# Graph attention on one core: scores in one group, attend by column tiles, logits earlier on VectorE

**Trace summary.** The page is one execution under the profiler, slowest core; times in us unless marked ns, Lnnn a source line. Parts: engine busy times, 40 slices in busy tenths (PEclk is TensorE's granted clock), DMA queues, the critical chain, the costliest instruction groups (busy, mean ns, idle before and its releaser), DMA issues.

```text
span 634.2 us, 18239 instructions
## 1 busy us (share of the span) xinstructions
PE 583.5 (92%) x6336; PEld 525.1 (83%) x6336; DVE 549.5 (87%) x809; ACT 467.8 (74%) x1868; POOL 176.7 (28%) x233
## 2 busy tenths in 40 slices
PE   5899999999999999999999999999999999999983
PEld 5788888889888889888889888889888889888962
DVE  4878898998898998898998898998898998898884
ACT  4587778777778777778777778777778777778772
POOL 1103233133233133233133233133233133233233
PEclk9999999999999999999999999999999999999985
DMA  7300222210222210222210222210222220211101
GB/s 245 117 18 18 84 84 83 83 62 21 83 83 83 83 58 24 83 83 83 83 59 23 83 83 83 83 59 24 83 83 83 83 63 20 83 58 51 52 26 50
DMA packets 32415, 44.18 MB, mean 70 GB/s; under 512 B 2320, under 2 KB 28304, under 8 KB 32400
## 3 DMA queue, kind: packets, MB, share of 16 engines
q1 hardware_dynamic: 32304, 43.98, 21.7%
q0 software_dynamic: 96, 0.00, 0.0%
HBM read 31.40 MB, written 12.58 MB: 69 GB/s over the span
## 4 chain that ended last, share of the span: by engine, by line
PE 51%; DVE 31%; issue 13%; ACT 2%; DMA 1%; DVEq 1%; SPq 0%; POOL 0%; POOLq 0%
PE ps_proj L293 17%; PE ps_proj L290 11%; PE ps_score L251 8%; DVE logits L469 8%; DVE neg_max L476 8%; PE ps_attT L269 6%; PE ps_score L229 6%; DVE xT_hi L446 6%; DVE probsT L485 3%; PE ps_att L240 3%; DVE normed L518 2%; DVE mask_pos L455 1%; DVE inv_sum L498 1%; ACT probs L350 1%; DMA w_raw<-in_wk 1%
## 5 line engine op out<-in xcount | busy, mean ns | idle before, releaser
L350 ACT ACTIVATE probs<-logits,neg_max 128x128 f32<-128x128 f32 x768 | 298.9, 393 | 0.1
L290 PE MATMUL ps_proj<-xT_hi,w_hi 128*128 128x256 f32 x576 | 173.6, 301 | 6.5 <-DVE w_lo L438 5.8
L290 PE MATMUL ps_proj<-xT_hi,w_lo 128*128 128x256 f32 x576 | 162.6, 282 | 0.0
L290 PE MATMUL ps_proj<-xT_lo,w_hi 128*128 128x256 f32 x576 | 162.5, 282 | 0.0
L350 ACT ACTIVATION_READ_ACCUMULATOR probs<-logits,neg_max 128x1 f32 x768 | 146.7, 191 | 0.0
L251 PE MATMUL ps_score<-ident,probs 128*128 128x128 f32 x768 | 97.4, 277 | 33.0 <-DVE logits L469 30.6
L469 DVE TENSOR_TENSOR logits<-ps_score,mask 128x1536 f32<-128x1536 f32 x64 | 112.3, 1754 | 8.3 <-PE ps_score L229 7.8
L476 DVE TENSOR_REDUCE neg_max<-logits 128x6 f32<-128x768 f32 x128 | 119.0, 931 | 0.0
L290 PEld LDWEIGHTS ps_proj<-xT_hi,w_hi 128*128 128x128 f32 x576 | 109.2, 190 | 10.8 <-DVE xT_lo L448 5.7
L251 PEld LDWEIGHTS ps_score<-ident,probs 128*128 128x128 f32 x768 | 84.7, 141 | 39.7 <-issue 34.2
L595 POOL TENSOR_TENSOR var_eps<-mean_var,eps 128x1 f32<-128x1 f32 x64 | 12.1, 190 | 354.0 <-DVE mean_var L544 354.0
(11 more groups left out here) (36 smaller groups left out, 763.6 us busy)
## 6 DMA issues: line engine op xcount, KB each, us to landing
xT_raw<-in_xT SPq DMA_DIRECT2D x32, 384.0 KB, 3.7
x_nat<-in_x SPq DMA_DIRECT2D x32, 384.0 KB, 3.4
out<-normed SPq DMA_DIRECT2D x32, 384.0 KB, 2.7
adj_raw<-in_adj SPq DMA_DIRECT2D x32, 128.0 KB, 3.2
w_raw<-in_wq SPq DMA_DIRECT2D x3, 192.0 KB, 3.7
w_raw<-in_wk SPq DMA_DIRECT2D x3, 192.0 KB, 6.3
w_raw<-in_wv SPq DMA_DIRECT2D x3, 192.0 KB, 6.4
bv_row<-in_bv SPq DMA_DIRECT2D x1, 192.0 KB, 5.6
```

The lines of the kernel that those rows point to most:

```text
L290: mm = pe.matmul(ps_proj[:, u % 2, 0:W2], w_half[:, u // C, c, m * P:(m + 1) * P], x_half[par][:, c, :], start=(n == 0), stop=(n == 3 * C ...
L350: e = act.activation(probs[t][:, j, c, :], logits[t][:, j, c, :], ACT.Exp, bias=neg_max[t][:, i:i + 1], accum_out=row_sum[(2 * par + s - b ...
```

**Starting point.**

| what | value |
|---|---|
| time, three runs | 636.31, 634.92, 637.1 us (median 636.31) |
| span of the profiled execution (its own time is not recorded apart from it) | 634.2 us |
| TensorE matmul busy | 583.5 us, 92% |
| VectorE busy | 549.5 us, 87% |
| ScalarE busy | 467.8 us, 74% |
| GpSimd busy | 176.7 us, 28% |
| mean granted TensorE clock | 0.987 |
| chain that ended last | TensorE 51%, VectorE 31%, issue 13% |

**Computes.**

```python
q, k, v = heads(x @ Wq + bq), heads(x @ Wk + bk), heads(x @ Wv + bv)
scores = einsum('bhqd,bhkd->bhqk', q, k) / sqrt(32) + beta * adj
scores = where(adj > 0, scores, -9e15)
probs = softmax(scores, axis=-1)
out = layernorm(x + einsum('bhqk,bhkd->bhqd', probs, v))
```

**Patch.** TensorE's scores of a graph, chunks 0, 1 and 2, become one group of 24 matmuls at the start of the slot. Attend goes through the four heads of a chunk, and so through all four column tiles, in turn, instead of two heads of every chunk and then the other two; it waits for both halves of `probsT` before its first matmul. On VectorE the logits come ahead of the first copy of v and of the split of x, and statistics and the first maximum come ahead of the second copy of v and of the split.

```diff
--- before.py
+++ after.py
@@ -213,23 +213,21 @@
 
         @block.tensor
         def _(pe):
-            def scores(p, par, s, chunks):
-
-                if chunks[0] == 0:
-                    if graph_exists(p, s, 2):
-                        pe.wait_ge(probsT_a, 2 * p + s - 1)
-                        pe.wait_ge(probsT_b, 2 * p + s - 1)
-                    elif graph_exists(p, s, 1):
-                        pe.wait_ge(logits_ready, 2 * p + s)
-                for c in chunks:
-                    if s == 0:
-                        pe.wait_ge(qk_copied, 6 * p + 4 + c)
+            def scores(p, par, s):
+
+                if graph_exists(p, s, 2):
+                    pe.wait_ge(probsT_a, 2 * p + s - 1)
+                    pe.wait_ge(probsT_b, 2 * p + s - 1)
+                elif graph_exists(p, s, 1):
+                    pe.wait_ge(logits_ready, 2 * p + s)
+                if s == 0:
+                    pe.wait_ge(qk_copied, 6 * p + 6)
+                for c in range(C):
                     for j in range(J):
                         rows = slice(HD * j, HD * j + HD)
                         mm = pe.matmul(ps_score[:, j, c * N:(c + 1) * N], qT[par][rows, c, s * N:(s + 1) * N],
                                        kT[par][rows, c, s * N:(s + 1) * N], start=True, stop=True)
-                if chunks[-1] == C - 1:
-                    mm.then_inc(scores_done, 1)
+                mm.then_inc(scores_done, 1)
 
             def turn_back(p, par, s):
 
@@ -261,10 +259,9 @@
                 if s:
                     pe.wait_ge(v_copied, 2 * p + 2)
                 v_of = v[par] if s else v[1 - par]
-                for half in range(2):
-                    if half == 1:
-                        pe.wait_ge(probsT_b, 2 * p + s)
-                    for c, j in ((c, half * J // 2 + j) for c in range(C) for j in range(J // 2)):
+                pe.wait_ge(probsT_b, 2 * p + s)
+                for c in range(C):
+                    for j in range(J):
                         h = J * c + j
                         mm = pe.matmul(ps_attT[HD * j:HD * j + HD, c * N:(c + 1) * N],
                                        v_of[:, 1 - s, h * HD:(h + 1) * HD], probsT[1 - s][:, j, c, :],
@@ -306,10 +303,8 @@
             def slot(p, par, s):
 
                 if graph_exists(p, s, 0):
-                    scores(p, par, s, (0,))
+                    scores(p, par, s)
                 unit(p, par, s, 0)
-                if graph_exists(p, s, 0):
-                    scores(p, par, s, (1, 2))
                 if graph_exists(p, s, 2):
                     turn_back(p, par, s)
                 unit(p, par, s, 1)
@@ -524,18 +519,18 @@
                 if graph_exists(p, s, 4):
                     stored = quad - 1 if not isinstance(p, int) or p >= 4 else None
                     normalize(p, par, s, stored)
+                if graph_exists(p, s, 0):
+                    make_logits(p, par, s)
                 if s == 0 and pair_exists(p):
                     copy_v(p, par, 0)
+                if graph_exists(p, s, 3):
+                    statistics(p, s)
+                if graph_exists(p, s, 0):
+                    make_max(p, s, 0)
+                if s == 0 and pair_exists(p):
+                    copy_v(p, par, 1)
                 if s == 1 and pair_exists(p + 2):
                     split_x(p + 2, par, quad + 2)
-                if graph_exists(p, s, 0):
-                    make_logits(p, par, s)
-                if graph_exists(p, s, 3):
-                    statistics(p, s)
-                if s == 0 and pair_exists(p):
-                    copy_v(p, par, 1)
-                if graph_exists(p, s, 0):
-                    make_max(p, s, 0)
                 if graph_exists(p, s, 3):
                     dve.wait_ge(stats_ready, 2 * p + s - 2)
                 if graph_exists(p, s, 0) and graph_exists(p, s, 1):
```

**Outcome.** Change in run time: -8.1%.

The changed kernel takes 584.16 us (median of four runs, 583.64 to 584.4) against 636.19 us before (also four): a ratio of 0.9186, 95% interval 0.9171 to 0.9201.

A forecast was written before the change was run, and what follows sets the result against it. The prediction took TensorE, 92% busy, as the bound before and after. Its terms, 1.0 + 0.2 - 0.2 = 1.0 us a pair, gave about 33 us over 32 pairs: 636.3 - 33 = 603 us, range 592 to 621.

The forecast's parts named there:

- TensorE stall at turning the probabilities: Odd slot: TensorE waits there for logits made after the split of x; logits first removes about 1.0 us a pair.
- the cast meet GpSimd's addition: VectorE's cast to xT_hi overlaps GpSimd's addition of y, 1.36 us against 0.55; behind the logits some 0.8 us comes back.
- TensorE stay the bound: Whole pair: with some 0.8 us of VectorE time back, TensorE still sets the end; otherwise gain near 0.4 us a pair.
- the order of the four column tiles: Attend on TensorE: going through four column tiles in turn was counted as nothing.
- scores in one group: TensorE's scores: one of two entries saved, each with 0.2 to 0.25 us idle; counted 0.1 per graph, 0.2 a pair.
- strongest way to the other side: Late v copies delay projections, attend waits for VectorE's copy: 0.6 us lost in each of 64 graphs, 642 us; slower chance 0.08.
- attend's wait for both halves: Attend's start on TensorE: waiting for both halves of probsT costs about 0.1 us per graph, 0.2 a pair.
- The first term: Odd slot: the 1.0 us a pair gained when TensorE's wait for the logits at turning goes.
- the other two: TensorE, per pair: 0.2 us saved by scores in one group, 0.2 us lost by attend waiting for both probsT halves.

**Why the kernel became faster, and why the prediction came out too high.**

A pair of graphs has an even slot (its first graph) and an odd slot (its second), and falls into two stretches: from VectorE's copy of the turned probabilities in the even slot to attend in the odd slot, and from there to the next even copy.

Main cause of the measured outcome (636.2 to 584.2 us): in the first stretch VectorE's work was the bound (busy 9.98 of 10.51 us, and by the chain it held the stretch up to the logits), and the new order shortens it by 1.13 us a pair (10.51 to 9.38 us). The split of x no longer stands ahead of the logits, so VectorE's 0.43 us of waiting before its copy of `probsT` goes, and the cast in the split no longer meets GpSimd's addition of y (1.36 to 0.55 us). Beside it TensorE's own orders take 0.63 us off the other stretch (8.51 to 7.88 us), where TensorE is busy throughout. Together that is 1.76 us a pair, about 53 us over 30 pairs; 52 were measured.

The parts do not simply add. VectorE's order by itself gave 633.5 us and TensorE's by itself 624.0 us, 3 and 13 us off where both together give 52. But VectorE's order has two parts of opposite sign while the scores come in two groups: moving only the split of x behind the logits, in the odd slot, everything else as before, took 611.1 us, 25 us off; the logits ahead of the copy of v, in the even slot, put on top of that, took 22 us back.

The prediction's steps, one by one:

- It had TensorE stall at turning the probabilities, 1.0 us a pair, and that stall go. The stall goes: 30.6 us of waits became 1.4. That the stretch then became 1.13 us shorter, near the 1.0, is in part luck: TensorE's idle time there fell only from 1.03 to 0.58 us, since a wait of attend for VectorE's copy came in its place, and the rest is work that TensorE no longer has in it (busy 9.48 to 8.80 us).
- It had the cast meet GpSimd's addition, and gain some 0.8 us behind the logits. Right, and shown apart from the change: with that addition alone held back until the split was done, all orders as before, the cast took 0.55 us and the kernel 613.7 us. The Trainium skill ("SBUF — State Buffer", section "Who interferes with whom") says that VectorE and GpSimd share a port pair, which a cast can want, and that the second to start waits until the first has finished. The trace agrees but for 0.13 us: the addition began at 309.55 and ended at 310.64, the cast began at 309.70 and ended at 311.06, that is 0.42 us behind the addition's end, where a cast alone takes 0.55.
- It had TensorE stay the bound. Half wrong. It is in the stretch that ends with the even slot's copy, where it is busy for 7.88 of 7.88 us; in the other VectorE is, with 9.28 of 9.38 us, and attend waits 0.45 us for its copy there. That wait is why what TensorE saves counts once a pair and not twice.
- It counted the order of the four column tiles as nothing. This is the first step that failed: attend's 24 matmuls took 0.79 us instead of 1.03, and with the old order of heads alone the changed kernel took 593.0 us, 8.9 us more, near the 7.5 us of 0.24 us once a pair and far from the 15 of twice. The Trainium skill ("TensorE: Matmul & The Clock Gate", section "Part 3: Packing small matmuls — row/col tiling") says that matmuls on distinct column tiles run at the same time; four in turn against two in turn fits it, though the 24 took 1.3 times less time and not half.
- It had scores in one group save 0.1 us per graph, a part of the price of an entry. This is the second step that failed, in two ways. On TensorE it was mis-sized: of the 0.63 us, attend has 0.24, which leaves 0.39 a pair, in one of its two slots, for the scores. By the chain the 24 scores take 0.88 us there instead of 0.43 + 0.66, and the turning back of the attention, which no longer comes right behind scores, 0.33 instead of 0.48: 0.36 of the 0.39. And with VectorE's new order in place it is not mainly TensorE's saving: one group has the scores done a projection earlier, so VectorE can start the logits at once (its waits for scores fell from 51.8 us with VectorE's order alone to 1.6 us) and then copy v before TensorE wants that accumulator. With the scores put back in two groups, all else as changed, the kernel took 635.7 us: while the even slot keeps its new order, the whole 52 us hang on it.
- Its strongest way to the other side was that late copies of v hold up the next projections. The mechanism is real. With VectorE's order alone projections waited for v in 31 pairs (12.8 us on the matmuls), and moving only the split, without the even slot's new order, gave 611.1 us against 633.5. It did not come about in the change, because there the logits, and so v, come early.
- It had attend's wait for both halves cost 0.1 us per graph. Too small where VectorE runs late: 16.0 us in 31 waits, about 0.5 us a pair. Only part of it is a price of the new wait, since VectorE sets that stretch anyway.

Taken together, the sum had 1.0 + 0.2 - 0.2 = 1.0 us a pair. The first term is 1.13 when the stretch is measured; the other two, in place of cancelling, are 0.63, and that, some 19 us over the pairs, is nearly the whole difference between the 603 us forecast and the 584 measured.

Left open: what the new order in the even slot (logits ahead of the copy of v) is worth once the scores come as one group, and what attend's joint wait costs by itself, were not run.

**What to carry to other kernels.**

An order on one engine is worth what its inputs allow: in the odd slot logits put ahead of the split gained 25 us by themselves, while in the even slot logits put ahead of the copy of v lost 22 as long as the scores came late. The move of the producer that looks like a saving of 0.1 us can decide over the whole effect, so a two-engine change is to be costed as one schedule and not as a sum of its parts. Where one operation shows two durations far apart, look for what runs on another engine at that moment; here one wait on GpSimd, with nothing else changed, was worth 23 us. And price each stretch between two handovers by the engine that sets it, since a saving counts only in the stretches where its engine is the bound. The changed kernel has a second such collision left: in the even slot VectorE's normalization takes 1.33 us while GpSimd adds `bv` to x, and 0.47 in the odd slot, where it starts ahead of GpSimd's addition; but TensorE sets that stretch and VectorE idles 1.13 us before its copy there, so nothing was to be gained from it yet (read from the trace, not run).

**What the runs showed of the hardware.**

- 24 matmuls of attend (128 rows, 32 columns each) took 1.03 us with two column tiles in alternation and 0.79 us with four in turn, about 43 and 33 ns each.
- Ahead of the scores, which use 32 rows, TensorE's weight loads stood idle: 0.20 us behind attend's matmuls of 32 columns, 0.25 us behind the even slot's projections of 384 columns (20.3 us in 94 such times before; 13.3 us in 63 after, when all scores come behind attend). Behind the odd slot's projections of 256 columns it was 0.13 us. The Trainium skill ("TensorEngine Tiling (Array Packing)", section "Key Properties") says that a change of the tiling mode drains TensorE; these rows fit it, but no run here sets a drain apart from other reasons for the idle time.
